# Reordering ScalarE, moving two operations to VectorE and adding filler products in a fused attention and expert stage

**Profiler page.** How to read it: one execution, slowest core, us unless ns; L and a number is a source line. 1 busy time by engine, 2 the same in 40 slices (tenths; PEclk the granted TensorE clock), 3 DMA queues, 4 the chain that set the end, 5 groups by cost and what they waited for, 6 DMA issues and landing times.

```text
span 538.4 us, 7085 instructions
## 1 busy us (share of the span) xinstructions
PE 353.0 (66%) x2486; PEld 240.0 (45%) x2486; DVE 250.9 (47%) x694; ACT 196.5 (36%) x337; POOL 249.8 (46%) x260
## 2 busy tenths in 40 slices
PE   2698799989898997799797186672433163444300
PEld 1465566665575655465442034452432163444300
DVE  8445476747646674646352214546769011111204
ACT  1455457666756674656463232110010030101000
POOL 4942603363536326554645601232400578878770
PEclk9858779989989997979899655556555576667755
DMA  6950012110313022356522000000200223333436
GB/s 185 328 189 2 1 37 70 55 58 18 80 44 76 2 62 61 87 205 176 171 66 83 9 3 1 0 0 1 78 0 3 54 61 47 46 46 48 36 34 234
DMA packets 28449, 37.14 MB, mean 69 GB/s; under 512 B 7798, under 2 KB 17366, under 8 KB 28156
## 3 DMA queue, kind: packets, MB, share of 16 engines
q1 hardware_dynamic: 20544, 29.77, 18.6%
q0 software_dynamic: 6144, 4.72, 6.5%
q10 hardware_dynamic: 1728, 2.23, 1.2%
HBM read 29.74 MB, written 6.84 MB: 68 GB/s over the span
## 4 chain that ended last, share of the span: by engine, by line
PE 20%; POOL 15%; DVE 12%; DMA 8%; issue 7%; ACT 4%; SPq 1%; ACTq 0%; DVEq 0%; POOLq 0%
POOL sums L1368 7%; POOL slots L1358 5%; PE ps L1170 3%; PE ps L922 2%; PE ps L1195 2%; DVE zbuf L551 2%; POOL xn L379 2%; PE ps L894 2%; DMA spread<-rw_rows 2%; ACT up_a L672 1%; PE ps L895 1%; PE ps L896 1%; DMA sums<-y_late,slot_row 1%; PE ps L1021 1%; DMA sums_in<-sums 1%
## 5 line engine op out<-in xcount | busy, mean ns | idle before, releaser
L415 POOL TENSOR_TENSOR hT<-hact,hbuf 128x512 f32<-128x512 f32 x52 | 66.2, 1277 | 121.3 <-DVE hbuf L542 58.9
L551 DVE SCALAR_TENSOR_TENSOR zbuf<-ps,b_sb,up_a 128x512 f32<-128x512 f32 x52 | 39.0, 750 | 69.8 <-ACT up_a L672 50.4
L922 PE MATMUL ps<-hT,wexp_sb 128*128 128x512 f32 x104 | 56.1, 622 | 1.3 <-POOL hT L415 1.3
L894 PE MATMUL ps<-xh,wh 128*128 128x512 f32 x104 | 52.6, 506 | 1.6 <-DVE zbuf L551 1.2
L663 ACT ACTIVATE hact<-zbuf 128x512 f32<-128x512 f32 x52 | 32.8, 631 | 51.1 <-DVE zbuf L551 51.1
L1358 POOL DMA_INDIRECT slots<-slot_rows,slot_row x32 | 31.0, 968 | 43.4 <-DMA slot_rows<-gsel 34.0
L895 PE MATMUL ps<-xl,wh 128*128 128x512 f32 x104 | 44.3, 426 | 0.0
L896 PE MATMUL ps<-xh,wl 128*128 128x512 f32 x104 | 43.8, 421 | 0.0
L672 ACT ACTIVATE up_a<-ps,b_sb 128x512 f32<-128x512 f32 x52 | 35.3, 679 | 10.8 <-PE ps L896 10.6
L1470 DVE TENSOR_TENSOR zbuf<-hact,ps 96x512 f32<-96x512 f32 x8 | 5.5, 683 | 71.8 <-PE ps L1558 71.8
L1549 PE MATMUL ps<-ident_sb,slots 128*128 128x128 f32 x32 | 8.0, 397 | 45.7 <-DMA slots<-slot_rows,slot_row 45.7
(11 more groups left out here) (203 smaller groups left out, 733.6 us busy)
## 6 DMA issues: line engine op xcount, KB each, us to landing
wexp_sb<-in_wexp SPq DMA_DIRECT2D x8, 640.0 KB, 7.9
spread<-rw_rows SPq DMA_DIRECT2D x16, 256.0 KB, 3.4
wexp_sb<-in_wexp SPq DMA_DIRECT2D x1, 2496.0 KB, 10.2
sums<-zeros SPq DMA_DIRECT2D x2, 1088.0 KB, 7.6
spread<-rw_rows SPq DMA_DIRECT2D x8, 224.0 KB, 3.1
wl_raw<-in_wexp SPq DMA_DIRECT2D x1, 1664.0 KB, 7.4
spread<-rw_rows SPq DMA_DIRECT2D x8, 192.0 KB, 4.6
spread<-rw_rows SPq DMA_DIRECT2D x8, 160.0 KB, 4.1
```

The source lines that it names most:

```text
L415: pool.tensor_tensor(hT[:, n % 2, :], hact[:, n % 2, :], hbuf[:, n % 2, :], ALU.mult).then_inc(h_ready, 1)
L551: dve.scalar_tensor_tensor(zbuf[:, n % 2, :], ps[:, GATE, :], w["b3"][:, k:k + 1], up_a[:, n % 2, :], ALU.add, ALU.mult).then_inc(z_ready, 1)
L894: pe.matmul(o, high, xh[:, cols], start=True, stop=False, skip_group_check=True)
L922: pe.matmul(ps[:, DOWN, :], w["wexp0"][:, k, 2 * P:3 * P], hT[:, n % 2, :], start=first, stop=final, skip_group_check=True).then_inc(h_use ...
```

**Timings so far.**

| | before |
|---|---|
| median time (3 runs) | 538.31 us |
| profiled execution's own time | 540.26 us |
| its span | 538.4 us |
| TensorE (PE) busy | 353.0 us, 66% |
| VectorE (DVE) busy | 250.9 us, 47% |
| ScalarE (ACT) busy | 196.5 us, 36% |
| GpSimd (POOL) busy | 249.8 us, 46% |
| mean granted TensorE clock | 0.754 of full speed |

**Computes.**

```
x = x + cross_attention(layernorm(x), context)       # 16 heads of 8
x = x + experts0(layernorm(x))    # 8 experts of 176, 2 chosen per token, and a shared one
x = x + gated_attention(layernorm(x), context)       # mLSTM, 4 heads of 32
x = x + experts1(layernorm(x))    # 32 experts of 96, 8 chosen, capacity 128

# experts0, for each token; z is (x@w1 + b1) * (x@w3 + b3)
h = silu(z)                       # = (tanh(z/2) + 1) * z/2
y = sum_e weight_e * (h_e @ w2_e + b2_e) + shared expert
```

**Patch.** ScalarE's step starts with the up copy and ends with the activation. The root for the normalisations of the second and third layer stays on GpSimd; the scaling goes to VectorE one step later. From hidden tile 32 on (`DVE_HIDDEN`), ScalarE's copy with a bias of one is left out, and VectorE multiplies tanh plus one by the weighed z in one operation. TensorE gets products of constants whose results nobody reads: 24 at each of two places at the start, and 4 in each step before the first expert tile.

```diff
+        DVE_HIDDEN = FIRST + 11
+        FILLERS, FIRST_FILLERS = 4, 24
...
             def step(s, n):                      # GpSimd
-                if 1 <= n <= EXPERT_TILES:
+                if 1 <= n <= DVE_HIDDEN:
                     hidden(n - 1)
...
                 if i == 3:
                     ln_root(pool, Bf, c)
-                    ln_scale(pool, Bf, c)
...
                 if t == 2:
                     ln_root(pool, C, c)
-                    ln_scale(pool, C, c)
...
+            def hidden(n):                       # VectorE
+                dve.wait_ge(tanh_done, n + 1)
+                dve.wait_ge(zr_ready, n + 1)
+                if n >= 2:
+                    dve.wait_ge(h_used, n - 1)
+                if n == DVE_HIDDEN:
+                    dve.wait_ge(h_ready, n)
+                dve.scalar_tensor_tensor(hT[:, n % 2, :], hact[:, n % 2, :], 1.0, hbuf[:, n % 2, :],
+                                         ALU.add, ALU.mult).then_inc(h_ready, 1)
...
+                if i == 4:
+                    ln_scale(dve, Bf, c)
...
+                if t == 3:
+                    ln_scale(dve, C, c)
...
                 attend(*divmod(s, SLOTS))
+                if DVE_HIDDEN + 2 <= n:
+                    if n - 2 < EXPERT_TILES:
+                        hidden(n - 2)
                 if 1 <= n <= EXPERT_TILES:
                     dve.wait_ge(z_ready, n)
                     weigh(n - 1)
...
                 act.activation(hact[:, n % 2, :], zbuf[:, n % 2, :], ACT.Tanh, scale=0.5).then_inc(tanh_done, 1)
+                if n >= DVE_HIDDEN:
+                    return
...
             def step(s, n):                      # ScalarE
+                if 0 <= n < EXPERT_TILES:
+                    up(n)
+                finish(s, n)
+                attend(*divmod(s, SLOTS))
                 if 1 <= n <= EXPERT_TILES:
                     activate(n - 1)
-                finish(s, n)
-                attend(*divmod(s, SLOTS))
-                if 0 <= n < EXPERT_TILES:
-                    up(n)
...
+            ones_and_zeros = ident[:, :].bitcast(BF16)
+
+            def stay_busy(products):
+                for _ in range(products):
+                    pe.matmul(ps[:, DOWN, 0:2 * P], ones_and_zeros[:, 0:P], ones_and_zeros, start=True, stop=True)
...
             def step(s, n):                      # TensorE
                 attend(*divmod(s, SLOTS))
+                if n < 0:
+                    stay_busy(FILLERS)
...
+            stay_busy(FIRST_FILLERS)
             ln_turn(A, 0)
+            stay_busy(FIRST_FILLERS)
             loaded_for(pe, "proj")
```

**After the run.** The edit saved 2.9% of the run time.

The changed kernel took 522.11 us (median of four runs, 520.15 to 525.62) where the kernel before took 537.92 us beside it: a ratio of 0.9708, 95% interval 0.9645 to 0.9772, some 16 us faster. The profiled execution took 520.15 us, its span is 517.4 us; the one before had a span of 538.4, so the two traces differ by a little more (21.0 us) than the medians. A few executions come out over 1.5% above the fastest of their kernel; the ratios leave them out, and where a trace is of such an execution, that of the kernel without fillers alone, only its clock is read.

A forecast was written before the change was run, and what follows sets the result against it. Three things in turn were taken to bound the kernel: the handover loop of expert tiles after attention, TensorE's waits for normalised tiles, and its half clock early on. Gains of 6 + 9 + 1 + 3 = 19 us gave 519 us, range 508 to 531.

The forecast's parts named there:

- Normalisation: Second and third layers: scaling four tiles takes about 2.0 us instead of 3.2, eight times, mostly awaited by TensorE; 9 us gained.
- Up first: While attention is interleaved with expert tiles, putting the up copy first shortens TensorE's small gaps; 1 us gained.
- the way to no gain: Fillers miss the clock, lengthen TensorE by some 9 us; VectorE, waiting for GpSimd's root, takes back the rest: 541 us.
- The loop behind the attention: Expert tiles after attention: dropped copy and up first make TensorE the bound, saving 0.35 to 0.4 us each, about 6 us.
- Fillers: Before the expert tiles, products nobody reads lift TensorE's half clock at 28 to 32 us; 3 us net gained.

**Why the time came out as forecast, and which steps of the prediction failed.**

Forecast were 519 us (508 to 531), measured 522.1 against 537.9 before. The total held by luck, as a sum of two large errors of opposite sign. **The main cause of the gain is the scaling of the normalisations on VectorE; the main cause that it is only 16 us is ScalarE's new order, which by itself is a loss.** With the scaling put back on GpSimd alone the changed kernel took 546.9 us (1.009 of before); with the old order put back alone it took 508.2 us (0.940).

- **Normalisation, 9 us forecast: the term was mis-sized by half.** With either order of ScalarE it is worth 3.8%, about 20 us (19 to 21 by the medians, 16 to 28 by single traces). The prediction took 0.49 us for a tile on VectorE from the four instructions at the very start (334 to 637 ns); later ones took 0.34. Four tiles thus take 1.12 us against GpSimd's 3.14 (4.33 at two of the last turns, beside VectorE's new products), 2.0 us less or more, eight times, 16 us. The rest fits what can follow a wait: after a 3.1 us wait in the kernel with GpSimd's scaling, four transposes took 1.12 us instead of 0.66 and the products started 0.43 us apart instead of 0.23, the half clock, for which the forecast had no term. TensorE's waits at the eight moved normalisations fell from 21.1 to 4.0 us; the 34.2 us that the forecast read for all normalisations also hold 10.2 at the very first one, which the fillers took away and not the scaling.

- **Up first (ScalarE's up copy at the head of its step), 1 us of gain forecast in the interleaved stretch: wrong sign, about 17 us of loss (3.1%, with either placement of the scaling; 10 and 23 us in single traces), and 26 us when it alone was put into the kernel before.** The prediction argued from TensorE's small gaps and did not follow what moves down when up moves to the head of an in-order list. ScalarE's list then begins with a wait for TensorE's up products (51 us of waits between 72 and 210 us, 8 before). It was idle about as long before, but mostly ahead of the tanh, which stood at the head and needs only a z that VectorE has made early; now attention's exponentials and copies stand behind the up product, and the tanh behind them all. While attention is interleaved, TensorE stands idle for 11.8 us with up first and 2.7 with up last, and about half of the difference arises in the first eight tiles, where no normalisation lies (35.9 against 31.2 us). Behind the tanh hang GpSimd's product, behind that in GpSimd's list the root, and behind the root VectorE's scaling: at one normalisation VectorE stood 4.31 us for the root with up first and 0.90 with up last. The forecast named VectorE's in-order wait for the root as the way to no gain, but blamed the moved scaling for it; the order is what lengthens it (12.5 us in all with up first, 7.3 with up last).

- **The loop behind the attention, 6 us forecast: right in size, and half wrong in cause.** A tile went from 2.68 to 2.25 us, TensorE's pace. With hidden product and copy put back, that stretch is 6.3 us longer; by times alone (0.972 against 0.971 of before) the part could not be told. The prediction gave the credit to dropping the copy and putting up first. With up last the tiles still follow at 2.25 us, and with up first but the copy kept, two tiles take 5.29. The dropped copy and VectorE's hidden product did it together (no run separates them); tanh 0.63, up 0.69 and z 0.75 make 2.07, which fits below TensorE's 2.25 us for a tile with the old order.

- **Fillers, 3 us forecast: right sign, somewhat more in the traces, not settled in time.** With the fillers the clock between 20 and 80 us was 0.97 to 1.00, without them 0.60 (left out of the changed kernel) and 0.72 (the kernel before). In two pairs of traces with the same order and scaling the part before the first expert tiles was 5.6 and 4.6 us shorter with fillers. Leaving the fillers out of the changed kernel moved the ratio only from 0.971 to 0.974, with an interval of about a per cent: at most some 8 us, perhaps nothing.

- The forecast's sum thus reads 6 + 9 + 1 + 3 = 19; measured it is roughly 12 for fillers and hidden product together (they alone: 0.978 of before), 20 for the scaling, less 17 for the order, about 15. (The three lead from one kernel to the other step by step, so they must add up to the whole; each alone is good to some 5 us.)

**What to carry to other kernels.**

Read a reordering in an engine's list from what it pushes back, not only from what it pulls forward: an operation that waits for another engine belongs behind the work that is ready or that others wait for. Where several parts change at once, a total that comes out as forecast proves none of them; put back one part at a time, and time each change of order alone. A chain of small operations that the busiest engine waits for in order costs its length and can cost the half clock after the wait, so move it to the faster engine first.

**What the runs showed of the hardware that was not expected.**

- A wait of TensorE can cost more than its length: with the scaling back on GpSimd, after 1.13 and 3.11 us without work, with one down product between, TensorE's products started 0.43 us apart (half clock) for some 8 us, and from 140 to 160 us the mean granted clock was 0.77. Waits of 1.95 to 3.4 us had such a drop behind them at five of that kernel's seven normalisations from 60 us on, and none at two (after 1.94 us, and at the last).
- Small products with results nobody reads kept the granted clock at 0.97 to 1.00 from 20 to 80 us where kernels without them had 0.60 and 0.72, and the attention steps there did not become longer for the added work: 5.6 and 4.6 us shorter.
- VectorE's scaling of a 128x128 tile took 334 ns when undisturbed and up to 846 ns. GpSimd's product of 128x512 took 1.28 us mostly, but 1.59 and 2.18 us where it began beside VectorE's work: the first beside the weighing (`hbuf`), which reads two tensors from SBUF, the second beside the last `kbd` operation, which reads one, and the weighing behind it. The other way round, the weighing, 0.68 us alone, took 1.10, 1.59 and 1.26 us where it began during GpSimd's product (at 89.67, 151.00 and 203.03 us of the changed kernel), and ended 0.54 to 0.56 us behind that product each time, as if it had waited for its end. The Trainium skill ("GPSIMD Engine Reference", section 1, Specifications) says that GpSimd's SBUF interfaces are shared with VectorE and contended when VectorE runs in a 2-port mode or with two SBUF inputs. These durations agree with that; no run here isolated it.
